# Two more groups of nodes sorted, more tiles ranked in the counting, and one comparison for the one-hots of a gathered unit

### Which function is being tuned?

```python
def graph_conv(x, src, dst, out_norm, in_norm, W, b):      # three times, each followed by elu
    h = x * out_norm[:, None]
    agg = segment_sum(h[src], dst) * in_norm[:, None]
    return agg @ W + b

def edge_layer(x, edge_index, edge_attr, ...):
    ea = edge_attr @ W_edge.T + b_edge
    agg = segment_sum(relu(x[src] + ea), dst)
    h = (x + agg) @ W1.T + b1
    h = relu(gamma * (h - mean(h, 0)) * rsqrt(var(h, 0) + 1e-5) + beta)
    return h @ W2.T + b2

x = layernorm(x + three_graph_convs(x, src, dst))
x = layernorm(x + edge_layer(x, stack([src, dst]), edge_attr))
```

### What was edited?

Eight windows are sorted instead of six. The chunks of windows 6 and 7 have 8 tiles and there are 25 for each, so there are 369 chunks with 2,646 tiles instead of 319 with 2,254; 271 units with 1,355 tiles are left to gather instead of 319 with 1,595. The loop goes by 369 steps, and 98 of them have a chunk and no unit. In all 1,810 tiles are ranked instead of 1,570: 440 in 110 rounds of the counting (one for every 3 lots instead of 5), and 1,370, as before, beside the dense products. A round reads its ranks with four operations with accumulated output instead of a product and a reduction, and the rows are clamped for two rounds at once. The one-hots of a gathered unit come from one comparison of 128x1120 elements instead of five of 128x224.

```diff
-SORTED = 6
+SORTED = 8
-EARLY = 200
+EARLY = 440
-EARLY_LOT, ROUND_EVERY = 48, 5
+EARLY_LOT, ROUND_EVERY = 40, 3
...
-STEP_OF = [n * GATHERS // len(CHUNKS_S) for n in range(len(CHUNKS_S))]
+STEPS = max(GATHERS, len(CHUNKS_S))
+STEP_OF = [j * STEPS // len(CHUNKS_S) for j in range(len(CHUNKS_S))]
 CHUNK_IN = {step: j for j, step in enumerate(STEP_OF)}
+UNIT_STEP = [n * STEPS // GATHERS for n in range(GATHERS)] + [STEPS]
+UNIT_IN = {step: n for n, step in enumerate(UNIT_STEP[:GATHERS])}
...
             def early_rank(r):
                 if r >= 0:
                     dve.wait_ge(s_eturn, r + 1)
-                    V.tensor_tensor(early_product, early_ps, early_hot[r % 2], ALU.mult).then_inc(s_eread, 1)
-                    dve.wait_ge(s_eread, r + 1)
-                    rows = early_rows[:, r * STREAMS:(r + 1) * STREAMS]
-                    link(V.tensor_reduce(rows, early_product.rearrange("p (s c) -> p s c", s=STREAMS), axis=AX.X, op=ALU.add))
-                    V.tensor_scalar(rows.bitcast(I32), rows, float(SORTED_ROWS - 1), 0.0, ALU.min, ALU.max).then_inc(s_erow, 1)
+                    if r:
+                        dve.wait_ge(s_eread, r)
+                    for n in range(STREAMS):
+                        cells, t = slice(n * BLOCKS, (n + 1) * BLOCKS), r * STREAMS + n
+                        last = V.scalar_tensor_tensor(out=early_product[:, cells], in0=early_ps[:, cells], scalar=1.0, in1=early_hot[r % 2][:, cells],
+                                                      op0=ALU.mult, op1=ALU.mult, accum_out=early_rows[:, t:t + 1])
+                    last.then_inc(s_eread, 1)
...
                 def unit_hots(n):
                     if n >= HOT_RING:
                         dve.wait_ge(s_gused, n - HOT_RING + 1)
-                    for k in range(UNIT):
-                        t = (FIRST_UNIT + n) * UNIT + k
-                        last = V.tensor_scalar(g_hot[:, n % HOT_RING, k, :], iota_win[:, 0:UNIT_NODES], dst_key[:, t:t + 1], None, ALU.is_equal)
-                    last.then_inc(s_ghot, 1)
+                    V.tensor_tensor(g_hot[:, n % HOT_RING, :, :].rearrange("p k (j e) -> p k j e", e=2),
+                                    iota_win[:, 0:UNIT_NODES].rearrange("p (o j e) -> p o j e", o=1, e=2).to_broadcast([P, UNIT, UNIT_NODES // 2, 2]),
+                                    g_place[:, n * UNIT:(n + 1) * UNIT, :].rearrange("p n (o e) -> p n o e", o=1).to_broadcast([P, UNIT, UNIT_NODES // 2, 2]),
+                                    ALU.is_equal).then_inc(s_ghot, 1)
...
-                for n in range(GATHERS):
-                    j = CHUNK_IN.get(n)
+                for step in range(STEPS):
+                    n, j = UNIT_IN.get(step), CHUNK_IN.get(step)
...
-                    add_rows(n)
+                    if n is not None:
+                        add_rows(n)
                     if j is not None:
                         chunk_low(j)
-                    unit_hots(n)
-                    unit_low(n)
+                    if n is not None:
+                        unit_hots(n)
+                        unit_low(n)
```

More of the change, by code:

```diff
@@ L306 @@
 READ_ITEM = [LOT_LIST[EARLY_LOT + ROUND_EVERY * r + LOT_BUFFERS].begin for r in range(ROUNDS)]
+READ_ITEM = [READ_ITEM[min(r - r % 2 + 2, ROUNDS - 1)] for r in range(ROUNDS)]
 PUT_CHUNK = [(n - TURN_AT) // P + STAGES + 2 for n in READ_ITEM]
-assert PUT_CHUNK[-1] < CHUNKS
+assert PUT_CHUNK[-1] < CHUNKS and ROUNDS % 2 == 0
 ITEMS_TO = [sum(ORDER.index(item.half) <= n for item in ITEMS) for n in range(HALVES)]
@@ L388 @@
 assert all(len(rank_windows(t)) <= 2 and (not wraps(t) or SORTED not in rank_windows(t)) for t in range(RANKED))
-assert all(RANK_SLOTS not in rank_windows(t) for t in range(RENEW_AT)) and all(min(rank_windows(t)) > 1 for t in range(RENEW_AT, RANKED))
+assert all(RANK_SLOTS not in rank_windows(t) for t in range(RENEW_AT)) and all(min(rank_windows(t)) > AGAIN for t in range(RENEW_AT, RANKED))
 Chunk = namedtuple("Chunk", "w row tiles blocks begins ends")
@@ L1061, in sorted_edges @@
                     load_attr(k)
-                for n in range(GATHERS):
[L1063 to L1066, removed]
+                for step in range(STEPS):
+                    if step in UNIT_IN and UNIT_IN[step] + ATTR_RING - 1 < GATHERS:
+                        load_attr(UNIT_IN[step] + ATTR_RING - 1)
+                    if step in CHUNK_IN and CHUNK_IN[step] + REC_RING - 1 < len(CHUNKS_S):
+                        load_recs(CHUNK_IN[step] + REC_RING - 1)
             def unsorted_edges():
@@ L1248, in put_records @@
                 for g in range(EARLY_TAKES, RANKED // GRAN):
-                    if g == EARLY_TAKES + 8:
+                    if g == EARLY_TAKES + 50:
                         renewed_rows()
@@ L1504, in bucket_keys @@
                 wrapped, change = key_sum[:, FIRST_GRANULE[RANK_SLOTS] * GRAN:], key_hi[:, FIRST_GRANULE[RANK_SLOTS] * GRAN:]
-                link(V.tensor_scalar(change, wrapped, -float(RANK_COLS), float(BLOCKS), ALU.add, ALU.min))
+                link(V.tensor_scalar(change, wrapped, -float(RANK_COLS), float(AGAIN * BLOCKS), ALU.add, ALU.min))
                 link(V.tensor_tensor(change, change, wrapped, ALU.subtract))
@@ L1514, in early_keys, with early_clamp @@
                 dve.wait_ge(s_load, 32)
[L1515 to L1521, removed]
+                link(V.tensor_scalar(early_digits, src_key[:, 0:EARLY], P.bit_length() - 1, None, ALU.logical_shift_right))
+                link(V.tensor_copy(early_keys16, early_digits.rearrange("p (n o) -> p n o", o=1).to_broadcast([P, EARLY, 2])))
+            def early_clamp(a, b):
+                rows = early_rows[:, a * STREAMS:b * STREAMS]
+                V.tensor_scalar(rows.bitcast(I32), rows, float(SORTED_ROWS - 1), 0.0, ALU.min, ALU.max).then_inc(s_erow, 1)
             def early_rank(r):
@@ L1536, in early_rank @@
                                     .to_broadcast([P, STREAMS, BLOCKS // 2, 2]), ALU.is_equal).then_inc(s_ehot, 1)
+                if r >= 2 and r % 2 == 0:
+                    early_clamp(r - 2, r)
+                if r == ROUNDS - 1:
+                    dve.wait_ge(s_eread, ROUNDS)
+                    early_clamp(r - 1, r + 1)
             def set_bounds():
@@ L2278, in sorted_node_windows @@
                 src_hot(0)
-                for n in range(GATHERS + 2):
-                    j = CHUNK_IN.get(n)
+                for step in range(STEPS + 2):
+                    n, j = UNIT_IN.get(step), CHUNK_IN.get(step)
                     following = j is not None and j + 1 < len(CHUNKS_S)
@@ L2285, in sorted_node_windows @@
                         chunk_attr(j + 1)
-                    if n < GATHERS:
+                    if n is not None:
                         unit_high(n)
@@ L2291, in sorted_node_windows @@
                         chunk_flat(j + 2)
-                    for q in ENDS_IN[n - 1]:
+                    for q in ENDS_IN[step - 1]:
                         window_hidden(q)
-                    for q in ENDS_IN[n]:
+                    for q in ENDS_IN[step]:
                         window_sums(q)
@@ L2749, in sorted_edge_sums @@
                         turned[0] = j + 2
-                    if 1 <= n <= GATHERS:
+                    if n:
                         unit_sums(n - 1)
-                    if n + 1 < GATHERS:
+                    if step == STEPS:
+                        unit_sums(GATHERS - 1)
+                    if n is not None and n + 1 < GATHERS:
                         unit_edges(n + 1)
```

45 lines of the change are left out of this document (26 added, 19 removed).

### What did one profiled run look like?

How to read it: one execution, slowest core, us unless ns; L and a number is a source line. 1 busy time by engine, 2 the same in 40 slices (tenths; PEclk the granted TensorE clock), 3 DMA queues, 4 the chain that set the end, 5 groups by cost and what they waited for, 6 DMA issues and landing times.

```text
span 7256.3 us, 112684 instructions
## 1 busy us (share of the span) xinstructions
PE 5536.2 (76%) x40673; PEld 3200.2 (44%) x40674; DVE 4279.8 (59%) x13768; ACT 2331.5 (32%) x4161; POOL 3986.3 (55%) x3857
## 2 busy tenths in 40 slices
PE   6789888898877777777777877677777766766677
PEld 4456665676433333333343333344444444444345
DVE  5589987799533343334344212576666666666666
ACT  3678777884100000000001111233333322222233
POOL 6257655574255445445554555565655566565563
PEclk8899999999888898888888888898889988888887
DMA  4323433432555565556565665111111111111111
GB/s 169 131 96 119 143 128 125 141 130 72 169 186 179 182 193 177 174 189 195 181 191 186 217 212 166 32 35 34 35 34 34 33 34 33 33 34 33 33 34 33
DMA packets 451598, 826.01 MB, mean 114 GB/s; under 512 B 174627, under 2 KB 282065, under 8 KB 444337
## 3 DMA queue, kind: packets, MB, share of 16 engines
q1 hardware_dynamic: 318206, 714.51, 29.3%
q0 software_dynamic: 118272, 78.57, 5.8%
q10 hardware_dynamic: 14562, 25.66, 1.3%
HBM read 619.11 MB, written 199.23 MB: 113 GB/s over the span
## 4 chain that ended last, share of the span: by engine, by line
PE 45%; DVE 16%; another core or an unknown queue 14%; issue 9%; ACT 5%; DMA 0%; POOLq 0%; SPq 0%; ACTq 0%; DVEq 0%
PE banks L2557 20%; PE banks L2718 5%; DVE tmp L1978 4%; ACT wide L2194 3%; PE banks L2469 3%; PE banks L2678 3%; PE banks L2645 2%; PE banks L2698 2%; DVE rows_f L1957 2%; DVE onehot L1965 2%; PE banks L2432 2%; PE banks L2539 2%; PE banks L2520 1%; PE banks L2439 1%
## 5 line engine op out<-in xcount | busy, mean ns | idle before, releaser
L1291 POOL DMA_INDIRECT rows_f<-table,src_key x1595 | 1585.1, 994 | 1052.4 <-DVE rows_f L1957 604.5
L1256 POOL DMA_INDIRECT sorted_recs<-onehot,rows x1280 | 1236.8, 966 | 1252.3 <-DMA onehot<-edge_recs_dram 760.2
L2194 ACT ACTIVATE wide<-banks 128x784 fp8e4<-128x784 f32 x1563 | 1211.8, 826 | 444.3 <-PE banks L2469 337.4
L2557 PE MATMUL banks<-wide,rows_f 128*128 128x512 fp8e4 (+1 forms) x4900 | 1259.2, 401 | 101.8 <-issue 97.8
L1161 POOL DMA_INDIRECT onehot<-edge_runs_dram,rows_f x472 | 690.9, 1464 | 618.1 <-DVE onehot L1402 460.5
L1734 DVE SCALAR_TENSOR_TENSOR onehot<-banks,onehot 128x98 f16<-128x98 f32 (+2 forms) x1066 | 286.0, 268 | 963.3 <-remote 434.3
L2645 PE MATMUL banks<-w_edge_blk,rows 80*128 80x320 f32 x638 | 290.6, 542 | 708.5 <-DVE rows_f L1957 559.1
L2469 PE MATMUL banks<-rows_f 128*128 128x196 f16 (+2 forms) x5011 | 680.7, 259 | 158.9 <-ACT wide L2194 102.3
L2432 PE MATMUL banks<-wide,onehot 128*128 128x392 fp8e4 x3125 | 797.4, 336 | 5.2 <-issue 5.0
L1950 DVE TENSOR_SCALAR rows_f<-banks,iota_p 128x512 f16<-128x512 f32 x319 | 239.5, 751 | 897.8 <-remote 432.2
L2718 PE MATMUL banks<-tmp,rows_f 128*128 128x512 f16 x2254 | 719.1, 473 | 0.5 <-DVE rows_f L1985 0.5
(11 more groups left out here) (385 smaller groups left out, 8619.5 us busy)
## 6 DMA issues: line engine op xcount, KB each, us to landing
wide<-counts SPq DMA_DIRECT2D x504, 896.0 KB
counts<-wide SPq DMA_DIRECT2D x49, 3136.0 KB
rows_f<-table,src_key POOLq DMA_INDIRECT x1595
sorted_recs<-onehot,rows POOLq DMA_INDIRECT x1280
sorted_recs<-rows SPq DMA_DIRECT2D x31, 640.0 KB
rows<-attr_dram SPq DMA_DIRECT2D x319, 40.0 KB
agg_a<-attr_dram ACTq DMA_DIRECT2D x50, 250.0 KB
agg_b<-attr_dram ACTq DMA_DIRECT2D x50, 250.0 KB
```

The source lines that it names most:

```text
L1256: G.indirect_dma_start(out=sorted_recs[:, :], out_offset=bass.IndirectOffsetOnAxis(ap=keys_of(t, t + 1).bitcast(I32), axis=0), in_=taken[g ...
L1291: G.indirect_dma_start(out=g_rows[:, n % ROW_RING, k, :], out_offset=None, in_=table32[:, :], in_offset=bass.IndirectOffsetOnAxis(ap=src_k ...
L2194: A.activation(win_counts[o.half % 2][:, :, d0:d0 + o.quads * QUAD].rearrange("p b (q c) -> p b q c", c=QUAD), counted, ACT.Copy, scale=UN ...
L2557: last = M(acc_d[m % 2].rearrange("p (h d) -> p h d", h=2)[:, 0:h, :], layer_rows[n][:, block, :], pieces[:, PLACE[k], 0:h, c * HALF:(c + ...
```

### How long did it take before?

| what | value |
|---|---|
| median of three runs | 7252.52 us (7249.11 to 7284.26) |
| the profiled execution, its own time | 7258.02 us |
| its span in the profile | 7256.3 us |
| mean granted TensorE clock | 0.882 |
| PE busy | 5536.2 us (76%) |
| VectorE (DVE) busy | 4279.8 us (59%) |
| ScalarE (ACT) busy | 2331.5 us (32%) |
| GpSimd (POOL) busy | 3986.3 us (55%) |
| gathers of rows of x, L1291 | x1595, 1585.1 us, mean 994 ns |
| one-hots of the sorted chunks, L1978 | x2254, 701.0 us, mean 380 ns |

### What was predicted before the run?

Loop steps were taken as bound by a TensorE-VectorE chain, the counting by busy VectorE and TensorE. Loop +170 and counting +45 made +215 us, lowered to +165: 7417 us, 8 times in 10 between 7250 and 7540.

### Did it help?

The edit cost 5.2% of the run time.

The changed kernel takes 7660.83 us, median of ten runs (7593.29 to 7736.52). The kernel before, in ten runs taken beside them, takes 7261.52 (7239.94 to 7287.86). The ratio is 1.0517, with a 95% interval of 1.0483 to 1.0552: slower by about 400 us between the two medians. The ratio leaves out the two slowest of the ten runs (7729.52 and 7736.52 us), whose granted clock was lower, and by it the change costs some 375 us. The profiled execution took 7656.6 us, its span is 7654.8 us, and the mean granted clock is 0.869 of full speed instead of 0.882.

The account below looks back on a forecast made before the run.

Parts of the forecast that it names:

- +45 us in the counting: Counting: of 80 us added to VectorE, 82% busy beside TensorE at 87%, some 45 us should reach the end.
- nothing in the dense products: Dense products: they keep their 1,370 ranked tiles, so no change in time was counted.
- +170 in the loop: Edge loop: 415 us for new steps, less 216 for missing units and 27 for the comparison, about 170 us more.
- a round of 1.5 us instead of 1.7 on VectorE: Counting: an old round costs VectorE about 1.7 us with small operations; the new should cost about 1.5.
- 80 us more on a busy engine: Counting: 110 rounds against 50 add 80 us to VectorE, which is 82% busy.
- 50 more steps at 8.3 us: Edge loop: 50 new 8-tile steps at 8.3 us, read from 240 gathers in 400 us, cost 415 us.
- 98 missing units at 2.2 us: Edge loop: 98 steps without a unit give back 2.2 us each, from VectorE, edge term, sums and handovers: 216 us.
- 0.1 us for each of 271 comparisons: Edge loop: one comparison saves perhaps 0.3 us of VectorE per unit, of which 0.1 is counted: 27 us.
- two tiles less: Edge loop: a 6-tile step takes 8.1 us against 8.3 for 8 tiles, a saving of only 0.27 us.
- The 50 us that the forecast took off its own sum of +215: Whole kernel: the chain may shorten more than counted when a unit is missing, so +215 us became +165.
- a chain between TensorE and VectorE: Edge loop: a step is bound by work going back and forth between these engines; GpSimd is not in it.
- The way to the other side: Edge loop: missing units save 4 us each, comparisons 0.5, rounds hide: near 7141 us; faster by over 0.5% had 0.16.

### Why was the prediction wrong?

The prediction was 7417 us, 7250 to 7540, and slower as the likeliest outcome. The kernel took 7660.83 us (7593.29 to 7736.52) beside 7261.52. The direction held, the size did not: +400 us instead of +165.

**The counting: the step that failed.** The prediction's terms were +45 us in the counting, nothing in the dense products and +170 in the loop; measured, in the profiled executions, were +241.5, -33.4 and +190.4. The prediction took the counting's 110 rounds instead of 50 as work of VectorE and TensorE: a round of 1.5 us instead of 1.7 on VectorE, 80 us more on a busy engine, "some 45 us should reach the end", a part for which no row spoke. The counting grew by 241.5 us, from 1887.0 to 2128.5. What was left out of the sum is the other thing that a ranked tile brings, an indirect DMA of GpSimd that stores its record, 1.29 us on GpSimd, 440 times instead of 200. GpSimd was busy 53% of the time from 1000 to 2000 us before and no engine waits for its stores, so I did not price them. With these 240 added stores alone left out and all rounds kept, the counting ended at 1965.2 us, 163 us earlier; 14 of these lie ahead of the first store that was left out and are a difference between two executions, so the stores cost some 150 us, 0.62 us each on average. This unpriced term is the main cause of the miss: the counting came out 196 us above its 45. The other 78 us are near the 80 us of VectorE work in the prediction, but that does not confirm it. They arise in the first half of the counting, where there are more rounds (56 instead of 32) and also more stores (200 instead of 120); in the stretch behind, 27 rounds more and no stores instead of 80 took 10 us less than before (506 and 516), and the round itself costs VectorE only about 1.2 us. The loss in whole has a second large part, the two windows more, told below; the prediction had its share in the loop.

**How the stores cost it.** Taking the late rounds' arithmetic away and keeping the stores made the counting longer still (2197.2 us), so the arithmetic is not it. In a stretch of equal work in the middle of the counting, 516 us before and 591 after, putting other work in the stores' place gave: nothing 506 us; plain GpSimd operations that hold it as long 515; direct DMAs of the same records from the same queue 533, on a chip somewhat slower for the kernel before too (7403 instead of 7258; the plain operations ran on the same one); indirect gathers of the same rows 686, on a chip where the counting of before has 533. So in this stretch neither the time that GpSimd is held nor the small records nor the writing costs the others, but the added indirect DMAs do. Behind the stretch a held GpSimd does cost: with plain operations in the stores' place the rest of the counting took 471 us, against 417 with nothing there and 408 before, since VectorE waited for late gathers of items, and that kernel was in whole as slow as the changed one (1.0535 and 1.0517). The changed kernel has 481 us there, but no wait for a gather; its loss lies in two halves that take 141 us instead of 69. What suffers is the handover between TensorE and ScalarE: TensorE waits 217 us for ScalarE's copies instead of 83, and ScalarE waits up to 20.9 us for sums whose recorded end is long past, while GpSimd issues one indirect DMA after another. In the stretch such waits of ScalarE sum to 65 us, without the stores to 1.7, with direct DMAs to 4.3, with plain operations to 10.6 and with gathers to 126. What in such a DMA holds up these handovers is not shown, nor why it does so in some places only: the 134 gathers of items that are left in the stretch without the stores do no harm, and after the worst place 120 indirect DMAs without a break go with a counting at its old pace. The Trainium skill, in "DMA: Bandwidth & Descriptors", section "SWDGE vs HWDGE vs iDMA", says that for any DMA issued from GpSimd, direct or indirect, software on GpSimd computes the descriptors and writes them to rings in SBUF, state from which VectorE locks it out while it runs in its 2-port mode. For GpSimd's own side the trace agrees in part: an indirect DMA takes GpSimd 0.96 us while VectorE stands still, and 1.40 us on average where VectorE works beside it; which of VectorE's instructions run in that mode no trace shows. Direct and indirect DMAs, which by that section go the same way, differ for the other engines: 533 and 591 us.

**The clock.** Part of the loss is a consequence. In the worst place TensorE works 1.1 us of the 4 from 1668 to 1672 us and hardly at all behind them, and the granted clock falls from 1.00 to 0.50, that is from 2.4 to 1.2 GHz; it is 0.54 in the 8 us in which TensorE works again, and 1.00 in those after. In the stretch of equal work it is 0.94 on average after, 1.00 without the late stores and 0.87 with gathers, in the order of their lengths. The Trainium skill, in "TensorE: Matmul & The Clock Gate", Part 1, describes the same fall to half speed after idleness; the trace agrees (1.00 to 0.50).

**The loop: near, with terms that erred against each other.** 50 more steps at 8.3 us, less 98 missing units at 2.2 us, less 0.1 us for each of 271 comparisons, made +170 us. The loop grew by 189 us between its first and last spreading comparison (2657 to 2846 us). With 440 tiles ranked in the counting but six windows sorted it grew by 33 us with as many steps as before, which no run explains; the two windows alone are then worth 155 us. Steps with a unit take 8.42 us on average and those without 5.85: a missing unit gives back 2.57 us, 0.4 more than I took, 36 us in all. The 8.3 us, read from gathers counted in a window, were too low: steps with 8 tiles took 8.6 us before, which makes 15 us more for 50 of them, and two tiles less save 0.5 us on average, not 0.27. The 50 us that the forecast took off its own sum of +215, in case the chain shortens more, were a guess that had 36 us for it and went the wrong way in whole, as the loop grew by more than its term. That the unit's work lies partly on a chain between TensorE and VectorE, and that GpSimd's 240 gathers fewer give nothing, fits: the median step with a unit takes 8.6 us in both kernels. The one comparison gave nothing at all instead of 27 us: alone in the kernel before it measured 1.0014 (0.9988 to 1.004). The way to the other side, a unit that saves 4 us, did not come.

**The dense products: not foreseen, small.** They were taken as unchanged, with the same 1,370 ranked tiles, and came out 33 us shorter (2618 to 2585). No run isolates why. That their length depends on the ranking beside them is shown: with 1,130 tiles instead of 1,370 they took 2427 us. This is the gain that ranking in the counting is for, 158 to 192 us for 240 tiles, and it is smaller than the 241 us that the counting pays. In the changed kernel it isn't even had, since the tiles of the two added windows take their place: with six windows sorted and 440 tiles ranked in the counting the kernel took 1.0145 (1.0095 to 1.0194) of the time before, and the two windows make the rest of the loss, 155 us in the loop and 158 in the dense products.

Why I overlooked it is readable in the method: GpSimd's idle share told me that it had room, and the list of waits that nobody waits for its stores. Both were true, and both speak only of waits on semaphores. A price that is put on bystanders shows in neither.

### What carries over to other kernels?

When work moves between stages, list everything that goes with a unit of it, on every engine and queue, also what nobody waits for: here 0.6 to 0.7 us for each of 240 indirect DMAs of a GpSimd that was half idle. If all compute engines become idler at once where one queue got more to do, suspect that queue, and test it by leaving out its entries alone, then by putting other work in their place, and look behind the stretch too, where a queue that is merely late shows. Compare kernels in a stretch of equal work, since totals also hold the clock, the chip and what other stages give back.

### What did the runs show of the hardware?

- Added indirect DMAs of GpSimd slowed down engines that don't wait for them: in one stretch of equal work 174 scatters cost 85 us, 0.49 us each. With 184 direct DMAs from GpSimd in their place it took 533 us (516 before, on a faster chip), and with plain operations for the same time 515 us. With gathers of the same rows it took 686 us, against 533 for the counting of before on that chip. Not all did: 134 other gathers in the same stretch, in groups of eight, and 120 indirect DMAs behind it went without such a loss.
- A direct DMA of a tile's 128 records takes GpSimd 0.54 us, an indirect one 0.96 us with VectorE idle, 1.40 us with VectorE at work and 1.29 us on average.
- ScalarE's waits for TensorE's sums lasted up to 20.9 us although the sums are recorded long before, with the DMA engines at 0.03 to 0.25 and GpSimd issuing without a pause. Removing 60 rounds of TensorE's and VectorE's work there made the counting 69 us longer, not shorter. Why is open.
- A comparison of 128x1120 f16 elements against a broadcast takes VectorE 732 ns, five of 128x224 take 1.02 us together.
